# Flamingo cross-attention loop: location groups of 8, 7 and 17 pairs, chunks of 4, 4, 7, 8 and 9, and the large encoder sum three additions later

## The chip, the cores and the metric

The kernel runs on one core of one Trainium2 chip. The metric is the device time of one execution in microseconds. The kernel before takes 1412.65 us, the median of three runs (1410.39 to 1415.2 us).

## The reference

The reference is a block of four stages on 16 batches of 64 tokens with 512 features: a recurrent attention decoder, a mixture of experts, an attention stage and a second mixture. Only the first stage is touched. It runs 64 steps, one for each token position, and each step needs the result of the step before. Cut to what the change touches, a step is

```python
f = conv(alpha, conv_w)                       # location features of the last step's weights
e = va . tanh(enc_proj + (s @ Wa_s.T)[:, None, :] + f @ Wa_f.T + ba)
alpha_new = softmax(where(mask, e, -1e30))    # over 64 context positions
g = alpha_new @ hbatch
y = tanh(g @ L_gy_w.T + L_gy_b + s @ L_sy.T) @ L_yy_w.T + L_yy_b
ig, fg, cg, og = split(tgt @ L_ys.T + s @ L_ss.T + g @ L_gs_w.T + L_gs_b)
c_next = sig(fg) * c + sig(ig) * tanh(cg);  s_next = sig(og) * tanh(c_next)
```

So the argument of the tanh is a sum of three things: the encoder's projection, which is fixed; the location term, which is known once the last step's weights `alpha` are; and the state's term `s @ Wa_s.T`, which comes last, since `s` is the last thing that a step makes.

## The kernel before

**Layout.** The 64 context positions are handled as 32 pairs: partitions 0 to 63 hold the 64 attention channels of one position, partitions 64 to 127 those of its neighbour. A pair has 16 columns, one for each batch, so the whole argument is a tile of 128 x 512. `GROUPS` (L28) cuts the 32 pairs into three location groups, each with a PSUM bank of its own (`loc`, L264); `CHUNKS` (L30) cuts the same 32 pairs into five chunks for the addition of the state, the tanh and the scores.

**A step.** The loop is a hardware loop of 32 passes, and each pass holds two steps, so the first step of a pass has the loop's branch ahead of it and the second has not. The four engines each have their own copy of the loop and meet through semaphores.

- TensorE multiplies the location weights with the last `alpha` for all pairs (`locations`, L1070, two matmuls for a pair) near the end of the step before, signalling each of the three groups when it is done. When the state arrives it computes the state's term `SW` (L1093), then for each chunk waits for its tanh and makes the scores with `va` (L1099; two matmuls for a pair, 64 in a step).
- VectorE holds the order that matters here (the rows from L496 on). `encoder_location(n)` (L486) reads a location group from PSUM, scales it and adds the fixed encoder term into `encloc`. It is one instruction (L489) over 16 columns for each pair in the group. `add_state(n)` (L507, the instruction is L510) adds the state's term to the columns of chunk n and writes `pact`. Group 0 is summed in the step before, in the shadow of the gates. Groups 1 and 2 are summed inside the step: group 1 after the new state is written, and group 2 after the second addition.
- `note` and `noted` are VectorE's waits on itself: an instruction that reads what another VectorE instruction wrote waits on the counter `dchain` until that one has finished.
- ScalarE takes the tanh of each chunk (L918) when its addition is done, later the exponential of the scores (L920), the gates (L923) and the cell (L925).

After the last score matmul of a step, VectorE takes the maximum over the positions (L528, `nmax`), and the rest of the step follows: exponential, normalisation, the new `alpha`, the context vector, the gates, the new state. Engines run their instructions in the order of the code.

Of the kernel before, what the change touches and what calls it, by code (L numbers as in the profile page):

```python
# [24 lines left out]
KWP = KW + 2 * PAD  # L25
NU = T // 2

GROUPS = [(0, 8), (8, 22), (22, 32)]  # L28

CHUNKS = [(0, 4), (4, 11), (11, 18), (18, 25), (25, 32)]  # L30
WTOP = 8192.0
E = 16
G, R, HD = 8, 4, 16
# [62 lines left out]

def build(nc, a, out):
    _, where = constants()
    with ExitStack() as ctx:
        def sb(name, shape, dt=F32):  # L100
# [9 lines left out]


        const = sb("const", [P, sum(n for _, n in where.values())])

        def cn(name, rows=P):
            at, n = where[name]
            return const[0:rows, at:at + n]
# [147 lines left out]
        def loc(u0, u1):  # L264

            n = max(n for n in range(3) if u0 >= GROUPS[n][0])
            return bank[(0, 7, 2)[n]][:, (u0 - GROUPS[n][0]) * B:(u1 - GROUPS[n][0]) * B]

# [109 lines left out]
        def _(v):  # L378
# [107 lines left out]
            def encoder_location(n):  # L486

                u0, u1 = GROUPS[n]
                return v.scalar_tensor_tensor(encloc[:, u0 * B:u1 * B], loc(u0, u1), wback[:, 0:1], enc[:, u0 * B:u1 * B],  # L489
                                              ALU.mult, ALU.add)  # L490
# [5 lines left out]
            with v.Fori(0, L // 2) as l2:  # L496
                for l in (2 * l2, 2 * l2 + 1):
                    k = [0]

                    def note(ins):  # L500
                        k[0] += 1
                        ins.then_inc(s["dchain"], 1)

                    def noted(back=0):
                        v.wait_ge(s["dchain"], base + l * PER + k[0] - back)

                    def add_state(n):  # L507
                        u0, u1 = CHUNKS[n]
                        sl = slice(u0 * B, u1 * B)
                        v.tensor_tensor(pact[:, sl].rearrange("p (u b) -> p u b", b=B),  # L510
                                        encloc[:, sl].rearrange("p (u b) -> p u b", b=B),
                                        SW.unsqueeze(1).broadcast_to([P, u1 - u0, B]), ALU.add).then_inc(s["pact_rdy"], 1)

                    v.wait_ge(s["loc_b"], l + 1)
                    note(encoder_location(1))
                    v.wait_ge(s["sw_rdy"], l + 1)
                    noted(1)
                    add_state(0)
                    noted()
                    add_state(1)  # L520
                    v.wait_ge(s["loc_c"], l + 1)
                    note(encoder_location(2))
                    add_state(2)
                    noted()
                    add_state(3)
                    add_state(4)
                    v.wait_ge(s["eb_rdy"], l + 1)
                    v.tensor_reduce(nmax[:, :], EB[0:B, 0:T], AX.X, ALU.max, negate=True).then_inc(s["nmax_rdy"], 1)  # L528
                    v.wait_ge(s["p_rdy"], l + 1)
                    note(v.reciprocal(rinv[:, :], SE))  # L530
                    noted()
                    v.tensor_scalar(dn[:, :], cn("spread", B), rinv[:, 0:1], PSCALE, ALU.mult, ALU.mult).then_inc(s["d_rdy"], 1)

                    v.wait_ge(s["at_rdy"], l + 1)
                    v.wait_ge(s["ahist_rdy"], l + 1)
                    v.tensor_copy(al2[:, 0, :], AT[:, 0:2 * B]).then_inc(s["al_rdy"], 1)  # L536
                    v.wait_ge(s["al_rdy"], 2 * l + 1)
                    v.tensor_tensor(al2[:, 1, :], AT[:, 0:2 * B], al2[:, 0, :], ALU.subtract).then_inc(s["al_rdy"], 1)
                    v.wait_ge(s["gt_rdy"], l + 1)
                    v.tensor_reduce(gsum[:, :, :], GT.rearrange("p q s b -> p q b s"), AX.X, ALU.add).then_inc(s["gs_rdy"], 1)  # L540
                    v.wait_ge(s["loc_a"], l + 2)
                    note(encoder_location(0))

                    v.wait_ge(s["tg_rdy"], l + 1)
                    v.scalar_tensor_tensor(la[UP, :], tg[0:HS, 0, :], 1.0, tg[0:HS, 1, :], ALU.add, ALU.mult)
                    note(v.scalar_tensor_tensor(lb[UP, :], tg[UP, 0, :], 1.0, c2[UP, :], ALU.add, ALU.mult))
                    noted()
                    v.scalar_tensor_tensor(c2[UP, :], lb[UP, :], 0.5, la[UP, :], ALU.mult, ALU.add).then_inc(s["c2_rdy"], 1)
                    note(v.tensor_scalar(og[UP, :], tg[UP, 1, :], 1.0, PSCALE, ALU.add, ALU.mult))
                    noted()  # L550
                    v.wait_ge(s["tc_rdy"], l + 1)
                    v.wait_ge(s["shist_rdy"], l + 1)
                    v.tensor_tensor(sst[UP, :], og[UP, :], tc[UP, :], ALU.mult)
                    note(v.tensor_tensor(s2[UP, :], og[UP, :], tc[UP, :], ALU.mult))
                    noted()
                    v.tensor_tensor(sst[0:HS, :], s2[UP, :], sst[UP, :], ALU.subtract).then_inc(s["s_rdy"], 1)
                    assert k[0] == PER
# [330 lines left out]
        def _(c):  # L888
# [25 lines left out]
            with c.Fori(0, L // 2) as l2:  # L914
                for l in (2 * l2, 2 * l2 + 1):
                    for n, (u0, u1) in enumerate(CHUNKS):
                        c.wait_ge(s["pact_rdy"], len(CHUNKS) * l + n + 1)
                        c.activation(th[:, u0 * B:u1 * B], pact[:, u0 * B:u1 * B], ACT.Tanh).then_inc(s["th_rdy"], 1)  # L918
# [104 lines left out]
        def _(t):  # L1023
# [43 lines left out]
            t.wait_ge(s["toep_rest"], 1)  # L1067
            FIRST = [u0 for u0, _ in GROUPS]

# [10 lines left out]

            U0 = GROUPS[0][1]
            (_, U1), (_, U2) = GROUPS[:2]

            t.wait_ge(s["alT_rdy"], 1)
# [3 lines left out]
            with t.Fori(0, L // 2) as l2:  # L1088
                for l in (2 * l2, 2 * l2 + 1):
# [5 lines left out]
                    t.matmul(EB[0:B, 0:T], ident[0:B, 0:B], maskb[:, :], start=True, stop=False)  # L1095
                    for n, (u0, u1) in enumerate(CHUNKS):
                        t.wait_ge(s["th_rdy"], len(CHUNKS) * l + n + 1)
                        for u in range(u0, u1):
# [285 lines left out]
```

## Time and profile before

| | us |
|---|---|
| median of three runs | 1412.65 |
| the profiled execution's own time | 1411.32 |
| span of the profiled execution | 1409.5 |
| the loop, first maximum to last (63 steps between them) | 60.7 to 578.3 |
| PE busy in the span | 1107.3 |
| DVE busy in the span | 642.0 |
| ACT busy in the span | 366.9 |

The span runs from the first instruction to the last; the execution's own time is 1.8 us longer than it. PE is TensorE's matmuls, PEld its weight loads, DVE VectorE, ACT ScalarE, POOL GpSimd. In a timeline a row gives the start, the duration, the engine, the line, the operation, the tiles (out<-in), the shapes and how many instructions were merged into the row; in brackets stands the idle time before it and what ended it. When a row merges several, its duration is the time that they cover together.

### The profile page before, as it was taken

How to read it: one execution, taken by the hardware profiler on the slowest of the kernel's cores; microseconds unless marked ns; L12 is line 12 of the kernel's file. 1: busy time of each engine (PE TensorE's matmuls, PEld its weight loads, DVE VectorE, ACT ScalarE, POOL GpSimd, SP SyncE). 2: the span in 40 equal slices, each digit the busy share in tenths (PEclk: the TensorE clock that was granted, in tenths of full speed). 3: DMA queues.
4: the chain of work that ended last, by engine and by line, in shares of the span. 5: the costliest groups of instructions: out<-in, count | busy, mean ns of one | idle time of the engine just before them, and what ended most of it. 6: DMA issues, size and time to landing. Idle time of an engine off the chain costs nothing.

```text
span 1409.5 us, 37093 instructions
## 1 busy us (share of the span) xinstructions
PE 1107.3 (79%) x14151; PEld 732.0 (52%) x14151; DVE 642.0 (46%) x2253; ACT 366.9 (26%) x1198; POOL 224.3 (16%) x423
## 2 busy tenths in 40 slices
PE   3877777777777777878799999995067758888887
PEld 1576767767676776633344444442033333456543
DVE  5655555555545555347322222222658875412235
ACT  2322222222222222110122222221067730133310
POOL 0000000000000000004111111113732301122222
PEclk7755555555555555579999999998579989999999
DMA  7000000000000000111499999995600020389963
GB/s 195 20 0 0 0 0 0 0 0 0 0 0 0 0 0 0 45 60 46 172 332 361 355 359 357 358 355 171 173 1 0 0 104 23 102 300 309 310 222 113
DMA packets 63857, 170.67 MB, mean 121 GB/s; under 512 B 7957, under 2 KB 24213, under 8 KB 57174
## 3 DMA queue, kind: packets, MB, share of 16 engines
q1 hardware_dynamic: 53750, 137.30, 27.2%
q0 software_dynamic: 10080, 33.04, 7.9%
q8 instruction: 13, 0.21, 0.1%
q14 instruction: 14, 0.11, 0.0%
HBM read 143.54 MB, written 26.77 MB: 121 GB/s over the span
## 4 chain that ended last, share of the span: by engine, by line
PE 52%; DVE 20%; ACT 9%; DMA 7%; issue 7%; POOL 3%; SPq 2%; DVEq 1%; ACTq 0%; POOLq 0%
PE bank L1229 12%; PE bank L1099 9%; PE bank L1243 6%; DMA region<-in_w 5%; PE bank L1120 4%; PE bank L1170 4%; PE bank L1187 3%; POOL hid L847 2%; PE bank L1110 2%; ACT pact L992 2%; PE bank L1076 2%; ACT prob L920 2%; ACT tg L923 1%; PE bank L1222 1%; DMA work<-hid_d,tli 1%
## 5 line engine op out<-in xcount | busy, mean ns | idle before, releaser
L1229 PE MATMUL bank<-region,work 128*128 128x512 f32 (+1 forms) x624 | 234.7, 520 | 20.3 <-DMA region<-in_w 19.2
L1229 PEld LDWEIGHTS bank<-region,work 128*128 128x128 f32 x624 | 114.6, 194 | 100.5 <-issue 77.3
L1099 PE MATMUL bank<-va,th 128*16 128x2 f32 x4096 | 126.3, 167 | 28.8 <-ACT th L918 28.8
L695 DVE SCALAR_TENSOR_TENSOR ga<-gth,bank 128x256 f32<-128x256 f32 (+1 forms) x78 | 28.7, 368 | 261.9 <-ACT gth L961 261.9
L1099 PEld LDWEIGHTS bank<-va,th 128*16 128x16 f32 x4096 | 119.2, 103 | 47.4 <-ACT th L918 45.8
L1076 PE MATMUL bank<-al,region 128*128 128x16 f16 x2080 | 115.9, 175 | 19.8 <-DVE al L536 18.9
L840 POOL DMA_INDIRECT work<-hid_d,tli x78 | 74.2, 951 | 342.6 <-PE bank L1222 310.3
L1243 PE MATMUL bank<-region,zT 128*128 128x512 f32 x250 | 120.8, 596 | 0.9 <-DVE zT L702 0.9
L1076 PEld LDWEIGHTS bank<-al,region 128*128 128x128 f16 x2080 | 105.5, 104 | 29.1 <-DVE al L536 27.3
L1078 PE MATMUL bank<-al,region 128*128 128x16 f16 x2080 | 106.7, 174 | 0.0
L1078 PEld LDWEIGHTS bank<-al,region 128*128 128x128 f16 x2080 | 102.2, 104 | 0.0
L918 ACT ACTIVATE th<-pact 128x112 f32<-128x112 f32 (+1 forms) x320 | 73.3, 281 | 108.1 <-DVE pact L510 108.1
L1030 PE MATMUL bank<-const,hid 128*128 128x128 f32 x128 | 26.6, 375 | 80.1 <-DVE hid L418 78.4
L1170 PE MATMUL bank<-region,hidT 128*128 128x512 f32 x192 | 86.7, 594 | 1.3 <-DMA region<-in_s 1.3
L961 ACT ACTIVATE gth<-bank 128x256 f32<-128x256 f32 (+1 forms) x78 | 26.7, 342 | 208.9 <-PE bank L1229 208.9
L489 DVE SCALAR_TENSOR_TENSOR encloc<-bank,wback,enc 128x128 f32<-128x128 f32 (+2 forms) x193 | 75.8, 393 | 9.2 <-issue 7.2
L1243 PEld LDWEIGHTS bank<-region,zT 128*128 128x128 f32 x250 | 47.6, 191 | 47.5 <-issue 44.5
L966 ACT ACTIVATE work<-bank 128x512 f32<-128x512 f32 x78 | 46.6, 598 | 88.0 <-PE bank L1243 84.7
L1222 PEld LDWEIGHTS bank<-const,work 128*128 128x128 f32 x312 | 39.6, 145 | 55.0 <-issue 36.0
L923 ACT ACTIVATE tg<-gsum,tscale 128x32 f32<-128x32 f32 x64 | 20.6, 321 | 179.9 <-DVE gsum L540 179.9
L1030 PEld LDWEIGHTS bank<-const,hid 128*128 128x128 f32 x128 | 20.3, 194 | 88.2 <-DVE hid L418 83.2
L510 DVE TENSOR_TENSOR pact<-encloc,bank 128x112 f32<-128x112 f32 (+1 forms) x320 | 65.3, 253 | 0.2 <-PE bank L1093 0.2
(223 smaller groups left out, 1675.1 us busy)
## 6 DMA issues: line engine op xcount, KB each, us to landing
region<-in_w SPq DMA_DIRECT2D x47, 1024.0 KB, 6.8
region<-in_w SPq DMA_DIRECT2D x78, 512.0 KB, 7.9
y_d<-work SPq DMA_DIRECT2D x78, 256.0 KB, 5.2
region<-in_w SPq DMA_DIRECT2D x31, 256.0 KB, 6.2
hid_d<-hid SPq DMA_DIRECT2D x16, 256.0 KB, 2.6
region<-in_s SPq DMA_DIRECT2D x3, 1024.0 KB, 4.8
xres<-in_x SPq DMA_DIRECT2D x8, 256.0 KB, 4.2
region<-comb_d SPq DMA_DIRECT2D x2, 1024.0 KB, 10.5
```

The source lines that it names most:

```text
L489: return v.scalar_tensor_tensor(encloc[:, u0 * B:u1 * B], loc(u0, u1), wback[:, 0:1], enc[:, u0 * B:u1 * B], ALU.mult, ALU.add)
L510: v.tensor_tensor(pact[:, sl].rearrange("p (u b) -> p u b", b=B), encloc[:, sl].rearrange("p (u b) -> p u b", b=B), SW.unsqueeze(1).broadc ...
L840: g.indirect_dma_start(out=xg[b % 2][:, :], out_offset=None, in_=hd[m], in_offset=bass.IndirectOffsetOnAxis(ap=tli[:, b:b + 1], axis=0)).t ...
L918: c.activation(th[:, u0 * B:u1 * B], pact[:, u0 * B:u1 * B], ACT.Tanh).then_inc(s["th_rdy"], 1)
L1076: ins = t.matmul(dst, toep[:, w], al2[:, 0, 0:B], start=(u in FIRST), stop=False)
L1078: ins = t.matmul(dst, toep[:, w], al2[:, 1, 0:B], start=False, stop=(u + 1 in FIRST or u == NU - 1))
L1099: ins = t.matmul(EB[0:B, 2 * u:2 * u + 2], th[:, u * B:(u + 1) * B], va2[:, :], start=False, stop=(u == NU - 1))
L1120: ins = t.matmul(GT[:, q, 0:2, 2 * j:2 * j + 2], cwh[:, k, j, q * P:(q + 1) * P], al2[:, :, B + 2 * j:B + 2 * j + 2], start=(k == 0), stop ...
L1170: ins = t.matmul(bank[p_][:, :], hidT[:, c, i * P:(i + 1) * P], wbuf1[3][:, c, :], start=(c == 0), stop=(c == HC - 1))
L1222: ins = t.transpose(bank[b.par][:, c * P:(c + 1) * P], xg[b.par][:, c * P:(c + 1) * P], ident)
L1229: ins = t.matmul(bank[2 + b.par][:, 0:2 * I], xgT[b.par][:, c, :], wbuf1[b.slot][:, c, 0:2 * I], start=(c == 0), stop=(c == HC - 1))
L1243: ins = t.matmul(bank[5][:, :], zT[b.par][:, c, :], wbuf2[b.slot][:, c, :], start=(c == 0), stop=(c == IC - 1))
```

## The change

Two tables and the order of two additions are changed. The location groups, 8, 14 and 10 pairs before, are 8, 7 and 17; the chunks, 4, 7, 7, 7 and 7 pairs before, are 4, 4, 7, 8 and 9. On VectorE the second addition no longer waits for the sum of group 1, the third does, and the sum of group 2 stands behind the third addition, with the wait for it directly behind it, ahead of the fourth. TensorE's matmuls are as many as before; those of pairs 15 to 21 go to the third group's bank.

```diff
-GROUPS = [(0, 8), (8, 22), (22, 32)]
-
-CHUNKS = [(0, 4), (4, 11), (11, 18), (18, 25), (25, 32)]
+GROUPS = [(0, 8), (8, 15), (15, 32)]
+
+CHUNKS = [(0, 4), (4, 8), (8, 15), (15, 23), (23, 32)]
...
                     add_state(0)
+                    add_state(1)
                     noted()
-                    add_state(1)
+                    add_state(2)
                     v.wait_ge(s["loc_c"], l + 1)
                     note(encoder_location(2))
-                    add_state(2)
                     noted()
                     add_state(3)
                     add_state(4)
```

On VectorE, from the sum of group 1 to the last addition of a step, before (`encloc` is the sum of encoder and location term, `pact` the argument of the tanh, `dchain` VectorE's counter of its own finished instructions):

```order
L489 SCALAR_TENSOR_TENSOR encloc<-bank,wback,enc 128x224 [waits loc_b]
L505 ISA [waits sw_rdy]
L510 TENSOR_TENSOR pact<-encloc,bank 128x64 [waits dchain]
L505 REGISTER_ALU
L510 TENSOR_TENSOR pact<-encloc,bank 128x112 [waits dchain]
L489 SCALAR_TENSOR_TENSOR encloc<-bank,wback,enc 128x160 [waits loc_c]
L510 TENSOR_TENSOR pact<-encloc,bank 128x112
```

and, at the same place, after:

```order
L489 SCALAR_TENSOR_TENSOR encloc<-bank,wback,enc 128x112 [waits loc_b]
L505 ISA [waits sw_rdy]
L510 TENSOR_TENSOR pact<-encloc,bank 128x64 [waits dchain]
L510 TENSOR_TENSOR pact<-encloc,bank 128x64
L505 REGISTER_ALU
L510 TENSOR_TENSOR pact<-encloc,bank 128x112 [waits dchain]
L489 SCALAR_TENSOR_TENSOR encloc<-bank,wback,enc 128x272 [waits loc_c]
L505 REGISTER_ALU
L510 TENSOR_TENSOR pact<-encloc,bank 128x128 [waits dchain]
L510 TENSOR_TENSOR pact<-encloc,bank 128x144
```

The first sum shrinks from 224 to 112 columns. The second grows from 160 to 272, stands behind three additions in place of two, and the addition behind it now waits for its end; before, the addition behind it touched only columns of group 1 and had no wait.

On TensorE, the score matmuls of a step (L1099, by chunk; the register instruction L1097 between them belongs to the wait for the chunk's tanh):

```order
+L1099 MATMUL bank<-va,th 16x2 x4
+L1097 REGISTER_ALU
 L1099 MATMUL bank<-va,th 16x2 x7
 L1097 REGISTER_ALU
-L1099 MATMUL bank<-va,th 16x2 x7
-L1097 REGISTER_ALU
-L1099 MATMUL bank<-va,th 16x2 x7
-L1097 REGISTER_ALU
-L1099 MATMUL bank<-va,th 16x2 x7
+L1099 MATMUL bank<-va,th 16x2 x8
+L1097 REGISTER_ALU
+L1099 MATMUL bank<-va,th 16x2 x9
```

The first chunk, ahead of these rows, is 4 pairs in both. The count is of pairs; the trace has two matmuls for each.

## Rows read from the trace of the kernel before

**Rows 1.** The page: its head, and the chain's shares by engine.

```profile
span 1409.5 us, 37093 instructions
PE 52%; DVE 20%; ACT 9%; DMA 7%; issue 7%; POOL 3%; SPq 2%; DVEq 1%; ACTq 0%; POOLq 0%
```

**Rows 2.** The loop as one window: length, PE, PEld, DVE, ACT, POOL, clock, DMA.

```profile
53.20:577.00 523.80, 409.56 (x11249) 367.09 (x11248) 268.56 (x1332) 129.12 (x572) 39.18 (x191) 0.51 0.00 0
```

**Rows 3.** Groups by shape in the loop: count, busy us, mean ns.

```profile
L510 DVE TENSOR_TENSOR pact<-encloc,bank 128x112 f32<-128x112 f32 x256 | 56.7, 263 | 0.0
L489 DVE SCALAR_TENSOR_TENSOR encloc<-bank,wback,enc 128x224 f32<-128x224 f32 x64 | 28.8, 451 | 8.6 <-issue 7.2 <-PE bank L1078 0.3
L489 DVE SCALAR_TENSOR_TENSOR encloc<-bank,wback,enc 128x160 f32<-128x160 f32 x64 | 24.1, 377 | 0.0
L489 DVE SCALAR_TENSOR_TENSOR encloc<-bank,wback,enc 128x128 f32<-128x128 f32 x64 | 22.5, 351 | 0.7 <-PE bank L1078 0.7
L510 DVE TENSOR_TENSOR pact<-encloc,bank 128x64 f32<-128x64 f32 x64 | 13.8, 216 | 0.2 <-PE bank L1093 0.2
L918 ACT ACTIVATE th<-pact 128x112 f32<-128x112 f32 x256 | 61.7, 288 | 11.2 <-DVE pact L510 11.2
L918 ACT ACTIVATE th<-pact 128x64 f32<-128x64 f32 x64 | 16.4, 256 | 96.9 <-DVE pact L510 96.9
```

**Rows 4.** VectorE's timeline, a pass's first step, ahead of its first addition.

```profile
303.65 0.17 DVE L554 TENSOR_TENSOR s<-og,tc 64x16 f32<-64x16 f32 x1
303.85 0.17 DVE L556 TENSOR_TENSOR sst<-s,sst 64x16 f16<-64x16 f32 x1
304.25 0.45 DVE L489 SCALAR_TENSOR_TENSOR encloc<-bank,wback,enc 128x224 f32<-128x224 f32 x1 [0.23 <-issue]
```

**Rows 5.** VectorE's timeline, same step, first to third addition.

```profile
304.62 0.39 DVE L510 TENSOR_TENSOR pact<-encloc,bank 128x64 f32<-128x64 f32 x2
304.93 0.38 DVE L489 SCALAR_TENSOR_TENSOR encloc<-bank,wback,enc 128x160 f32<-128x160 f32 x1
305.23 0.26 DVE L510 TENSOR_TENSOR pact<-encloc,bank 128x112 f32<-128x112 f32 x1
```

**Rows 6.** VectorE's timeline, the pass's second step, to its first addition.

```profile
312.35 0.45 DVE L489 SCALAR_TENSOR_TENSOR encloc<-bank,wback,enc 128x224 f32<-128x224 f32 x1
312.76 0.22 DVE L510 TENSOR_TENSOR pact<-encloc,bank 128x64 f32<-128x64 f32 x1
```

**Rows 7.** TensorE's timeline, the state's term in both steps.

```profile
304.08 0.25 PE L1093 MATMUL bank<-sst,ws 128*128 128x16 f16 x3 [0.60 <-DVE sst L556]
312.38 0.25 PE L1093 MATMUL bank<-sst,ws 128*128 128x16 f16 x3 [0.60 <-DVE sst L556]
```

**Rows 8.** ScalarE's timeline, first step, tanh of chunks 0 and 2.

```profile
304.87 0.26 ACT L918 ACTIVATE th<-pact 128x64 f32<-128x64 f32 x1 [1.40 <-DVE pact L510]
305.52 0.30 ACT L918 ACTIVATE th<-pact 128x112 f32<-128x112 f32 x1 [0.18 <-DVE pact L510]
```

**Rows 9.** TensorE's weight loads for the scores, first step, three windows.

```profile
305.17 0.21 PEld L1099 LDWEIGHTS bank<-va,th 128*16 128x16 f32 x5 [0.79 <-ACT th L918]
305.87 0.31 PEld L1099 LDWEIGHTS bank<-va,th 128*16 128x16 f32 x9
305.88 0.51 PEld L1099 LDWEIGHTS bank<-va,th 128*16 128x16 f32 x16
```

**Rows 10.** The chain that ended last: start, us, what.

```profile
298.89 0.23 DVE nmax L528
305.18 1.99 PE bank L1099 x64
307.19 0.22 DVE nmax L528
315.33 0.22 DVE nmax L528
```

**Rows 11.** Line L528: count, duration, first and last start.

```profile
L528 DVE TENSOR_REDUCE nmax<-bank x64: 211/213/214, 60.7 to 578.3; 16x1 f32<-16x64 f32 x64
```

## The prediction

> **What bounds the kernel now.** I read the page first: the span is 1409.5 us, and of the chain that ended last PE has 52% and DVE 20% [rows 1]. The reader should see that no engine fills it; work is handed from one to the other. The loop is 523.8 us of this, and the change touches nothing else. In it PE is busy for 410 us, DVE for 269 and ACT for 129, and the granted clock is 0.51, the lower of its two levels, 1.2 GHz [rows 2]. Line L528, one instruction in each step, has 64 rows from 60.7 to 578.3 us [rows 11], so a step takes 517.6 / 63 = 8.22 us; two neighbouring steps take 298.89 to 307.19 and 307.19 to 315.33, that is 8.30 and 8.14 [rows 10]. So what the change does in a step counts 64 times, as long as it moves `nmax`, on which the rest of the step hangs.
>
> Then the timelines of one pass, from the new state to `nmax`. I set 0 at the first addition.
>
> First step. The sum of group 1 (224 columns) starts at 304.25, the addition at 304.62 [rows 4, 5]. The state's term is done on PE at 304.08 + 0.25 = 304.33 [rows 7], 0.29 earlier, so it is the sum that holds the addition. Second step: the sum starts at 312.35, the addition at 312.76 [rows 6]; the state's term is done at 312.63 [rows 7], only 0.13 earlier. There the spacing from sum to addition is 0.41, not the 0.37 of the first step, so the engine could have gone on sooner: the addition waits for the state's term, and 0.13 us is what that signal and the wait's register work cost.
>
> Behind the addition (at 0): second addition 0.13 (both cover 0.39, and one of 112 columns takes 0.26), sum of group 2 at 0.31, third addition at 0.61 [rows 5], its tanh at 0.90 [rows 8], its scores at 1.25 [rows 9], `nmax` at 2.57 in either step [rows 5, 6, 10]. Score matmuls start every 0.027 us: 16 weight loads cover 0.51 and 5 cover 0.21, and 0.30 / 11 is 0.027 [rows 9]. The first chunk starts at 0.55; 22 matmuls for chunks 0 and 1 end their turn at 0.55 + 22 x 0.027 + 0.02 = 1.16, and chunk 2 starts at 1.25. So PE waits 0.09 us for the third tanh, and from there 42 matmuls run without a break. The line that ends last is: sum of group 2, third addition, its tanh, 42 matmuls.
>
> **The change part by part.**
>
> *The smaller first sum.* From 160 to 224 columns the spacing to the next instruction rises from 0.30 to 0.37 [rows 4, 5], 0.0011 us a column. With 112 columns fewer the first step's addition comes 0.125 us earlier. The state's term would allow it at 304.33 + 0.13 = 304.46, 0.16 earlier, so 0.125 stands. In the second step the addition waits for the state already: 0. Gain 0.125 us in 32 steps.
>
> *The order behind it.* Second addition at 0.13; third, without a sum ahead, at 0.26 (a 64-column addition to the next takes 0.13); the 17-pair sum at 0.26 + 0.18 = 0.44 (a 112-column addition to the next is 0.31 - 0.13). Scores of chunks 0 to 2, 30 matmuls, run from 0.55 to 1.37; their tanhs are in time, as the third's comes at 0.26 + 0.29 = 0.55 and its scores may start at 0.90, when PE is still in chunk 1 (to 0.99).
>
> *The larger second sum.* No row has 272 columns. Means are 377 ns for 160 columns and 451 for 224 [rows 3]; 48 columns more at 74 / 64 ns give 507. Bounds: not under the 451 of the smaller one, not over 451 x 272 / 224 = 548. I take 0.505, as 128 to 224 columns (351 to 451) gives 501 and the steeper pair 507. It ends at 0.945.
>
> *The added wait.* The fourth addition now reads what this sum writes and must wait for its end. What such a wait costs: L554 starts at 303.65, takes 0.17, and L556, which waits for it, starts at 303.85, 0.03 behind its end [rows 4]. So the fourth addition starts at 0.98. Queued behind it are the fifth and `nmax`; ScalarE waits for both additions, and PE for ScalarE. From addition to tanh is 0.29, from tanh to scores 0.35 (third chunk: 0.61, 0.90, 1.25). 16 more columns add 0.016 (64 to 112 costs 216 to 263 ns) and 0.011 (256 to 288 ns) [rows 3]. Scores of chunk 3 start at 0.98 + 0.306 + 0.361 = 1.65; PE has been idle since 1.37, 0.28 us in place of 0.09.
>
> The Trainium skill (VectorE: DVE Perf Modes, the section on the TRN2 errata) gives a vector operation from PSUM 120 cycles and one for each column, at 0.96 GHz; for 272 columns that is an estimate of 0.41 us, and 0.36 for 224. The spacing rows agree with that (0.37), the durations (0.45) are longer: the figure is what the next independent instruction waits, not a dependent one. By it the fourth addition would start at 0.85, and the change would be near zero; that is rival three, priced below from rows.
>
> *The end of a step.* In place of 42 matmuls 34 follow, 8 x 0.027 = 0.214 less: `nmax` at 1.65 + (2.57 - 1.25) - 0.214 = 2.755, that is 0.18 later, counted from the addition. The fifth chunk does not bind: its tanh can start at 1.50 and its scores at 1.87, and PE is ready at 1.65 + 0.43 = 2.08.
>
> *What costs nothing.* The matmuls of pairs 15 to 21 in another bank: same count, and the group signals arrive before the state does (VectorE shows no long wait for L1078, 0.3 us in all [rows 3]). ScalarE's widths: it idles between chunks.
>
> Sum: 32 x (0.18 - 0.125) + 32 x 0.18 = 1.8 + 5.8 = 7.6 us. On the profiled execution's 1411.32 us that is 1418.9; this execution is 1.33 us under the median of the runs, 1412.65, so I forecast 1420.3. With the sum of group 2 at 451 ns 3.5 us less (64 x 0.055), 1416.8; at 548, 2.7 us more, 1423.0.
>
> **The rivals.**
>
> 1. *The large sum hides and PE runs through (faster).* If scores of chunk 3 were ready by 1.37, 64 matmuls would run without a break from 0.55: `nmax` at 0.55 + 22 x 0.027 + 1.32 = 2.46, 0.11 earlier than now. 32 x (0.11 + 0.125) + 32 x 0.11 = 11.0 us, to 1401.7. For it: PE's waiting is the only thing at stake, and the third chunk's wait does vanish. Against: 0.28 us would have to disappear from a chain of which each link has a row. It decides as soon as the fourth addition starts by 0.70.
> 2. *The second step gains too.* If the sum, not the state, holds the addition there as well, 32 x 0.125 = 4.0 us come off: 1416.3. For it: 0.41 against 0.37 is a small difference to read a cause from.
> 3. *The fourth addition goes by spacing, not by the end of the sum.* Spacing at 272 columns is 0.37 + 48 x 0.0011 = 0.42, so it would start at 0.86, 0.12 earlier: 64 x 0.12 = 7.7 us off, 1412.6. Against: L556 behind L554.
> 4. *The smaller sum brings nothing* because something else holds the first step's addition: 4.0 us more, 1424.3. The sum starts late there (304.25, behind the branch), so the state's signal and the register work may be as late as it.
>
> **How the numbers follow.** Forecast 0.77; rivals 0.04, 0.06, 0.06 and 0.07 in this order. A measurement of this kernel tells about 0.3%, 4.2 us, from no change: 1408.4 to 1416.9. Slower: the forecast, less 0.02 at its lower edge, and rival four, 0.82. Same: rivals two and three and those 0.02, 0.14. Faster: rival one, 0.04. The range takes the bounds of the large sum, rival two and rival four with the spread of the runs, 1415 to 1425; rivals one and three are left out.
>
> **What would show it.** In the changed profile: sum of 112 columns to the first addition 0.24 in the first step of a pass, still about 0.40 in the second; the 272-column sum near 505 ns; the fourth addition 0.03 behind its end, 0.98 from the first; PE's weight loads broken before chunk 3 for 0.28 us and nowhere else; steps of 8.36 and 8.32 us in place of 8.30 and 8.14. Wrong if the fourth addition starts before the sum ends, if scores run unbroken, or if the second step's addition moves.

## The result and the profile after

The changed kernel takes 1421.11 us, the median of six runs (1419.89 to 1425.61), against 1411.44 us for the kernel before in its six (1407.02 to 1415.2). The ratio is 1.0073, with a 95% interval from 1.005 to 1.0097: it is slower, by something between 7 and 14 us. The forecast was 1420.3 us, in a range of 1415 to 1425, and slower with a chance of 0.82.

First the page of the changed kernel, its head and the shares of the chain by engine, which answer [rows 1]:

```profile
span 1422.7 us, 37093 instructions
PE 48%; DVE 23%; ACT 8%; DMA 8%; issue 7%; POOL 3%; SPq 2%; DVEq 1%; ACTq 0%; POOLq 0%
```

PE's share of the chain fell from 52% to 48%, DVE's rose from 20% to 23%. This profiled execution took 1424.55 us, 3.4 us above the median of its runs. The loop as one window (length, PE, PEld, DVE, ACT, POOL, clock, DMA), as in [rows 2], and the maximum over the positions (count, duration, first and last start), as in [rows 11]:

```profile
53.20:587.00 533.80, 414.36 (x11291) 368.09 (x11290) 275.92 (x1333) 129.41 (x572) 39.01 (x191) 0.51 0.00 0
L528 DVE TENSOR_REDUCE nmax<-bank x64: 211/213/213, 60.7 to 586.8; 16x1 f32<-16x64 f32 x64
```

The clock is 0.51 as before. From the first maximum to the last it is 526.1 us in place of 517.6: the loop lost 8.5 us in 63 steps, 0.135 us in each. That length is the best measure here. It is the same work in each step and hardly varies, whereas the program behind it, which no kernel of this study touches, takes 831.2 us from the last maximum to the end of the span before, 835.9 in this execution, and between 829.0 and 838.4 in the seven kernels below. So of the 13.2 us between the two spans 4.7 us are that spread and not the change.

VectorE's timeline in the first step of a pass, from the sum of group 1 to the fourth addition; it answers [rows 4, 5]:

```profile
308.22 0.33 DVE L489 SCALAR_TENSOR_TENSOR encloc<-bank,wback,enc 128x112 f32<-128x112 f32 x1 [0.23 <-issue]
308.47 0.52 DVE L510 TENSOR_TENSOR pact<-encloc,bank 128x64 f32<-128x64 f32 x3
308.91 0.49 DVE L489 SCALAR_TENSOR_TENSOR encloc<-bank,wback,enc 128x272 f32<-128x272 f32 x1
309.44 0.29 DVE L510 TENSOR_TENSOR pact<-encloc,bank 128x128 f32<-128x128 f32 x1
```

The three additions at the head now run one behind the other, from 308.47. The 272-column sum starts at 308.91 and ends at 309.40, and the fourth addition follows at 309.44, 0.04 behind its end: this is the added wait. Then ScalarE's tanh of chunks 3 and 4 and PE's weight loads from chunk 3 on (what [rows 8, 9] show for the third chunk):

```profile
309.76 0.54 ACT L918 ACTIVATE th<-pact 128x128 f32<-128x128 f32 x2 [0.44 <-DVE pact L510]
310.12 0.37 PEld L1099 LDWEIGHTS bank<-va,th 128*16 128x16 f32 x11 [0.22 <-ACT th L918]
```

Both rows have idle time in brackets: ScalarE stood still for 0.44 us until this addition (0.18 at the third chunk before), PE's loads for 0.22 until this tanh (none shown before). PE's bracket counts from the end of the last load, and one load takes 0.10 us. From start to start the two loads are 0.33 us apart, where the others follow every 0.027, so PE loses 0.30 us here; before, it lost 0.10 ahead of the third chunk. The chain of waits says the same (start, us, what; it answers [rows 10]):

```profile
308.99 0.42 DVE encloc L489
309.44 0.30 DVE pact L510
309.76 0.32 ACT th L918
310.12 1.08 PE bank L1099 x34
311.23 0.22 DVE nmax L528
```

Before, one piece of the chain was 64 score matmuls, 1.99 us. Now only the last 34 are on it, and ahead of them stand the large sum, the fourth addition and its tanh.

In the second step of the pass (VectorE, then the state's term on PE in both steps; [rows 6, 7] before):

```profile
316.38 0.33 DVE L489 SCALAR_TENSOR_TENSOR encloc<-bank,wback,enc 128x112 f32<-128x112 f32 x1
316.79 0.22 DVE L510 TENSOR_TENSOR pact<-encloc,bank 128x64 f32<-128x64 f32 x1
308.04 0.25 PE L1093 MATMUL bank<-sst,ws 128*128 128x16 f16 x3 [0.60 <-DVE sst L556]
316.41 0.25 PE L1093 MATMUL bank<-sst,ws 128*128 128x16 f16 x3 [0.60 <-DVE sst L556]
```

From the sum to the addition it is 0.41 us as before, though the sum has half the columns: the addition comes 316.79 - 316.66 = 0.13 behind the state's term, as before. In the first step the spacing fell from 0.37 to 0.25.

### The profile page after: what moved, and what is told of

It reads as the page before. It is cut to its first block, busy times and chain, and to the rows that moved or that the text cites. A ratio compares the mean times of both kernels' runs of the same rounds, so it can differ in the third digit from the quotient of the medians.

```text
span 1422.7 us, 37093 instructions
## 1 busy us (share of the span) xinstructions
PE 1117.7 (79%) x14151; PEld 736.4 (52%) x14151; DVE 649.1 (46%) x2253; ACT 367.3 (26%) x1198; POOL 223.8 (16%) x423
## 4 chain that ended last, share of the span: by engine, by line
PE 48%; DVE 23%; ACT 8%; DMA 8%; issue 7%; POOL 3%; SPq 2%; DVEq 1%; ACTq 0%; POOLq 0%
PE bank L1229 13%; PE bank L1243 6%; DMA region<-in_w 5%; PE bank L1099 5%; PE bank L1170 4%; PE bank L1120 4%; DVE pact L510 3%; DVE encloc L489 3%; PE bank L1187 3%; POOL hid L847 2%; PE bank L1110 2%; PE bank L1076 2%; ACT pact L992 2%; ACT prob L920 2%; ACT tg L923 1%
## 5 line engine op out<-in xcount | busy, mean ns | idle before, releaser
L1229 PE MATMUL bank<-region,work 128*128 128x512 f32 (+1 forms) x624 | 238.8, 528 | 17.6 <-DMA region<-in_w 16.6
L1099 PE MATMUL bank<-va,th 128*16 128x2 f32 x4096 | 129.9, 167 | 34.0 <-ACT th L918 25.4
L1099 PEld LDWEIGHTS bank<-va,th 128*16 128x16 f32 x4096 | 118.9, 103 | 56.6 <-ACT th L918 56.6
L918 ACT ACTIVATE th<-pact 128x64 f32<-128x64 f32 (+3 forms) x320 | 73.4, 284 | 121.2 <-DVE pact L510 121.2
L510 DVE TENSOR_TENSOR pact<-encloc,bank 128x64 f32<-128x64 f32 (+3 forms) x320 | 65.9, 255 | 5.0 <-PE bank L1093 0.5
```

The costliest lines, as they stand in the source:

```text
L1099: ins = t.matmul(EB[0:B, 2 * u:2 * u + 2], th[:, u * B:(u + 1) * B], va2[:, :], start=False, stop=(u == NU - 1))
L1229: ins = t.matmul(bank[2 + b.par][:, 0:2 * I], xgT[b.par][:, c, :], wbuf1[b.slot][:, c, 0:2 * I], start=(c == 0), stop=(c == HC - 1))
```

## The experiments

In the profiles of all kernels the loop is measured from the first `nmax` to the last.

| kernel | loop, us | against before | median, us (runs) | ratio to before, 95% |
|---|---|---|---|---|
| before | 517.6 | | 1411.44 (6) | |
| the change | 526.1 | +8.5 | 1421.11 (6) | 1.0073 (1.005 to 1.0097) |
| order_only | 513.4 | -4.2 | 1406.96 (10) | 0.9978 (0.9962 to 0.9993) |
| sizes_only | 528.1 | +10.5 | 1423.01 (4) | 1.0082 (1.0052 to 1.0111) |
| no_wait_for_large_sum | 517.9 | +0.3 | 1409.60 (10) | 0.9997 (0.9981 to 1.0013) |
| addition_under_sum | 508.2 | -9.4 | 1398.99 (6) | 0.9924 (0.9903 to 0.9946) |
| balanced_13 | 512.4 | -5.2 | 1403.71 (5) | 0.9961 (0.994 to 0.9983) |
| large_sum_split | 526.0 | +8.4 | 1417.34 (4) | 1.0056 (1.0038 to 1.0074) |
| small_sum_late | 548.1 | +30.5 | 1442.59 (1) | |

The change's ratio is to the median of 1411.44 us. Those of the experiments are to runs of the kernel before on their own chip (medians 1410.2 us for the first four, 1409.28 for the last three). The first edit below is against the kernel before, all others are against the changed kernel.

My theory was that the size of the late sum makes the change slow and not its place. The first rival was that the place, with its wait, does; a second, that the wait alone does.

**The order alone.** Groups and chunks of the kernel before.

```diff
                     add_state(0)
                     noted()
                     add_state(1)
+                    add_state(2)
                     v.wait_ge(s["loc_c"], l + 1)
                     note(encoder_location(2))
-                    add_state(2)
                     noted()
                     add_state(3)
```

> Groups 8, 14 and 10 and chunks 4, 7, 7, 7, 7 as before; only the order of the change: the sum of group 2 (10 pairs) behind the third addition, and the wait for it ahead of the fourth. My theory, that the size of the late sum and not its place makes the change slow: third addition 0.31 us behind the first, the 160-column sum from 0.49 to 0.87, fourth addition at 0.90, scores of chunk 3 at 1.54, when PE has just done 36 matmuls (0.55 + 36 x 0.027 + 0.02 = 1.53). So nearly no stall, nmax 0.08 us earlier than before in each step, 64 x 0.08 = 5 us: about 1406.5. Rival, that the late place with a wait behind it costs by itself: the sum of the change costs 0.19 us in a step wherever it is, and this kernel would be 6 to 12 us slower than before, 1418 to 1423.

VectorE, first step of a pass: second and third addition, the sum of group 2, the fourth addition; and the maximum's line:

```profile
301.15 0.45 DVE L510 TENSOR_TENSOR pact<-encloc,bank 128x112 f32<-128x112 f32 x2
301.51 0.38 DVE L489 SCALAR_TENSOR_TENSOR encloc<-bank,wback,enc 128x160 f32<-128x160 f32 x1
301.93 0.27 DVE L510 TENSOR_TENSOR pact<-encloc,bank 128x112 f32<-128x112 f32 x1
L528 DVE TENSOR_REDUCE nmax<-bank x64: 210/211/213, 59.0 to 572.4; 16x1 f32<-16x64 f32 x64
```

The first addition of this step is at 301.03. The 160-column sum starts 0.48 behind it and the fourth addition 0.90, as reckoned. The loop is 4.2 us shorter than before, a little less than the 5 expected. So the place and the wait behind it are no loss with this sum; they are a gain. The first rival falls.

**The sizes alone.** Groups and chunks of the change, the large sum back behind the second addition.

```diff
                     add_state(0)
                     add_state(1)
-                    noted()
-                    add_state(2)
                     v.wait_ge(s["loc_c"], l + 1)
                     note(encoder_location(2))
+                    noted(1)
+                    add_state(2)
                     noted()
                     add_state(3)
```

> Groups 8, 7, 17 and chunks 4, 4, 7, 8, 9 as in the change; the sum of group 2 back in its old place behind the second addition. My theory: the 17-pair sum then holds the third addition (at 0.25 + 0.42 = 0.67), its scores start at 1.32 in place of 0.98 and 48 matmuls follow: nmax at 2.80 from the first addition, 0.04 later than in the changed kernel and 0.24 later than before; 64 x 0.24 less 32 x 0.12 for the first addition is 11 us: about 1422.5. Rival, that the place is at fault: 0.12 us in 32 steps is gained and nothing is lost, 1407.7.

VectorE's first step (first addition at 308.80), the loads of chunk 2, the maximum:

```profile
309.06 0.50 DVE L489 SCALAR_TENSOR_TENSOR encloc<-bank,wback,enc 128x272 f32<-128x272 f32 x1
309.47 0.26 DVE L510 TENSOR_TENSOR pact<-encloc,bank 128x112 f32<-128x112 f32 x1
310.11 0.26 PEld L1099 LDWEIGHTS bank<-va,th 128*16 128x16 f32 x7 [0.26 <-ACT th L918]
L528 DVE TENSOR_REDUCE nmax<-bank x64: 211/213/213, 60.1 to 588.2; 16x1 f32<-16x64 f32 x64
```

The third addition now starts at 0.67, since the 272-column sum holds the engine for 0.41 ahead of it, and PE's loads stand still for 0.26 us before chunk 2. The loop is 10.5 us longer than before. With the order that the change gave up, its sizes are 2 us worse than with its own: the loss is the sizes'. In the new order they cost 526.1 - 513.4 = 12.7 us, in the old one 10.5. The two halves do not simply add up, -4.2 and +10.5 against +8.5 together, as each moves the link that ends last.

**The wait alone.** The fourth and the fifth addition read the fixed encoder term, without the location term of pairs 15 to 31.

```diff
-                                        encloc[:, sl].rearrange("p (u b) -> p u b", b=B),
+                                        (encloc if n < 3 else enc)[:, sl].rearrange("p (u b) -> p u b", b=B),
...
                     note(encoder_location(2))
-                    noted()
                     add_state(3)
```

> The changed kernel, but the fourth and the fifth addition read the fixed encoder term in place of its sum with the location term, so they need not wait for the 17-pair sum; the location term of pairs 15 to 31 is left out of the scores. What the wait alone is worth. My theory: the addition follows the sum at 0.86 in place of 0.98, the next scores start at 1.53 in place of 1.65, the loop is 64 x 0.12 = 7.5 us shorter than the changed kernel's: about 1413.5, near the kernel before. Rival, that the sum holds the engine to its end, wait or not: no difference to the changed kernel, 1421.

```profile
304.10 0.50 DVE L489 SCALAR_TENSOR_TENSOR encloc<-bank,wback,enc 128x272 f32<-128x272 f32 x1
304.51 0.28 DVE L510 TENSOR_TENSOR pact<-enc,bank 128x128 f32<-128x128 f32 x1
L527 DVE TENSOR_REDUCE nmax<-bank x64: 210/212/213, 59.6 to 577.5; 16x1 f32<-16x64 f32 x64
```

In VectorE's rows the sum starts at 304.10 and takes 0.50 us; the addition starts at 304.51, 0.09 before the sum's end. In the changed kernel it started 0.04 after it. The loop is 8.2 us shorter than the changed kernel's, where 7.5 was expected, and as long as that of the kernel before. (The median, 1409.6, is 4 us under the 1413.5 that was worked out from the changed kernel's median; the loop is the closer measure.) So the sum does not by itself hold the engine to its end, as the rival had it, and the wait is worth 0.13 us in a step, about all that the change lost; but without it the large sum still leaves nothing of the gain that the smaller first sum and the order bring.

**An addition under the sum.** The 13-pair sum is late as in the change, and an addition that does not need it stands behind it.

```diff
-GROUPS = [(0, 8), (8, 15), (15, 32)]
+GROUPS = [(0, 8), (8, 19), (19, 32)]
-CHUNKS = [(0, 4), (4, 8), (8, 15), (15, 23), (23, 32)]
+CHUNKS = [(0, 3), (3, 8), (8, 15), (15, 19), (19, 24), (24, 32)]
...
                     note(encoder_location(2))
-                    noted()
                     add_state(3)
+                    noted()
                     add_state(4)
+                    add_state(5)
```

> Groups 8, 11 and 13, six chunks of 3, 5, 7, 4, 5 and 8 pairs: the 13-pair sum stands behind the third addition as in the change, but the fourth addition (4 pairs of group 1) does not need it and runs under its latency; the fifth waits for it. My theory: scores start at 0.52 in place of 0.55, PE never waits for a tanh from there, 64 matmuls in a row, nmax 0.14 us earlier than before in each step, and the first addition 0.05 earlier in each first step: 64 x 0.14 + 32 x 0.05 = 10.5 us, about 1401. Rival one, that each further chunk costs PE or ScalarE a start of its own (0.05 us or more in a step): 3 us less gain, 1404 or above. Rival two, that PE's break is no loss because something else holds nmax: no difference to before, 1411.5.

VectorE's rows from the sum on, the chain's piece of score matmuls, and the maximum, which is L529 here:

```profile
299.02 0.43 DVE L489 SCALAR_TENSOR_TENSOR encloc<-bank,wback,enc 128x208 f32<-128x208 f32 x1
299.37 0.36 DVE L510 TENSOR_TENSOR pact<-encloc,bank 128x64 f32<-128x64 f32 x2
299.11 1.90 PE bank L1100 x64
L529 DVE TENSOR_REDUCE nmax<-bank x64: 210/212/214, 59.0 to 567.2; 16x1 f32<-16x64 f32 x64
```

The sum runs from 299.02 to 299.45; the fourth addition starts inside it at 299.37. The chain again holds all 64 score matmuls in one piece, 1.90 us from 299.11 on, 0.09 less than the 1.99 before, which is the wait for the third tanh that [rows 10] had in it. The loop is 9.4 us shorter than before, the kernel 0.8% faster (1398.99 us, ratio 0.9924): a version that beats both. A gain of 10.5 was expected; `nmax` came 0.12 us earlier and not 0.14. On average over the first steps PE started at 0.52 behind the first addition, as expected, and `nmax` came at 2.44, not 2.43. PE does not run quite without a wait: its first chunk is six matmuls, and the load that opens the second chunk follows 0.045 us behind the one ahead of it, in place of 0.027. That is most of what is missing. Rival one, 0.05 us or more for a further chunk, falls, and with it rival two.

**The cut alone.** The order of the change untouched, only the two tables differ.

```diff
-GROUPS = [(0, 8), (8, 15), (15, 32)]
+GROUPS = [(0, 8), (8, 19), (19, 32)]
-CHUNKS = [(0, 4), (4, 8), (8, 15), (15, 23), (23, 32)]
+CHUNKS = [(0, 4), (4, 8), (8, 19), (19, 25), (25, 32)]
```

> The order of the change, untouched, with groups 8, 11 and 13 and chunks 4, 4, 11, 6 and 7: only the cut differs. PE has 38 matmuls to run before chunk 3 in place of 30, and the late sum has 208 columns in place of 272. My theory: the third addition (176 columns) at 0.26, the sum at 0.50 to 0.93, the fourth addition at 0.97 as in the changed kernel, scores of chunk 3 at 1.63, when PE has just done its 38 matmuls at 1.59; 26 follow: nmax about 0.07 earlier than before in each step and the first addition 0.05 earlier in each first step, 6 us: 1405. Against the kernel with an addition under the sum that tells what the wait for the sum still costs, 4 us. Rival, that the wait makes the break whatever the cut: 0.28 us of break stays and it is no faster than before, 1411 or above.

```profile
301.72 0.43 DVE L489 SCALAR_TENSOR_TENSOR encloc<-bank,wback,enc 128x208 f32<-128x208 f32 x1
302.18 0.43 DVE L510 TENSOR_TENSOR pact<-encloc,bank 128x96 f32<-128x96 f32 x2
301.77 1.93 PE bank L1099 x64
L528 DVE TENSOR_REDUCE nmax<-bank x64: 210/212/214, 59.7 to 572.1; 16x1 f32<-16x64 f32 x64
```

In VectorE's rows the sum runs from 301.72 to 302.15 and the fourth addition follows at 302.18, behind its end as in the change, 0.97 behind the first addition at 301.21, at the same moment as in the change. Yet the loop is 5.2 us shorter than before, where 6 was expected: PE had 38 matmuls to go on with, not 30. The added wait is not a loss in itself; it is one when PE has run dry before it ends. Nor is it the sum's length by itself that loses: the 208 columns end 0.94 us behind the first addition, the 272 of the change 0.93. What differs is the pairs that stand ahead of the wait, 19 against 15, and, less, the width of the chunk behind it, 6 pairs against 8.

The chain's piece of score matmuls (the row of L1099) shows how little is left: all 64 are in one piece, 1.93 us. PE's loads run on at 0.027 us from the third chunk to the fourth, where the wait stands. Their one break is ahead of the 11-pair third chunk, 0.05 us, which the expectation had not. The kernel above is a further 4.2 us ahead, the size that was expected, but not for the cause that was expected: the wait costs nothing here. PE starts 0.56 behind the first addition here (301.77 - 301.21) and 0.53 there (299.11 - 298.58), since the first chunk there has 3 pairs and not 4, and the piece of 64 is 1.90 us there and not 1.93. These two make 0.06 us in a step.

**The large sum cut in two.** The change with two instructions of 8 and 9 pairs in place of one of 17. Not shown: `encoder_location` takes the pairs as an argument, and the count of notes in a step is 8 in place of 7.

```diff
-                    note(encoder_location(2))
-                    noted()
+                    note(encoder_location(2, CHUNKS[3]))
+                    note(encoder_location(2, CHUNKS[4]))
+                    noted(1)
                     add_state(3)
+                    noted()
                     add_state(4)
```

> The changed kernel with its 17-pair sum cut in two instructions, 8 and 9 pairs, one behind the other in the same place; the fourth addition waits for the first alone, the fifth for the second. My theory: the wait goes, since the first sum ends at 0.44 + 0.35 = 0.79, but the second holds the engine until 0.44 + 0.26 + 0.28 = 0.98, the very time at which the wait had ended; no difference to the changed kernel within 1 us, 1420.5. Rival, that the wait for the long sum is the cost and a cut hides it: the fourth addition at 0.85 as where it did not wait at all, 7 to 8 us less, 1413.

```profile
308.72 0.62 DVE L489 SCALAR_TENSOR_TENSOR encloc<-bank,wback,enc 128x128 f32<-128x128 f32 x2
309.26 0.28 DVE L510 TENSOR_TENSOR pact<-encloc,bank 128x128 f32<-128x128 f32 x1
L530 DVE TENSOR_REDUCE nmax<-bank x64: 211/213/213, 60.6 to 586.6; 16x1 f32<-16x64 f32 x64
```

Both halves take VectorE from 308.72 on, and the fourth addition starts at 309.26, before the second half's end at 309.34: it no longer waits for an end. But it starts 0.54 behind the first half's start, and in the change it started 309.44 - 308.91 = 0.53 behind that of the whole sum. The loop is as long as the changed kernel's, 526.0. So what counts is when VectorE gets to the addition; taking the wait away put a second instruction in its place, and the two hold VectorE for 0.54 us where the one, without a wait behind it, held it for 0.41. The median of its four runs, 1417.34, lies 3.8 us under the change's, where at most 1 was expected and the loop explains 0.1; the rest of the program was 6.9 us shorter in the profiled execution (829.0 against 835.9), with the same code.

**What holds the first addition.** The 7-pair sum moved from ahead of the first addition to behind the second.

```diff
-                    v.wait_ge(s["loc_b"], l + 1)
-                    note(encoder_location(1))
                     v.wait_ge(s["sw_rdy"], l + 1)
-                    noted(1)
+                    noted()
                     add_state(0)
                     add_state(1)
+                    v.wait_ge(s["loc_b"], l + 1)
+                    note(encoder_location(1))
                     noted()
```

> The changed kernel with the 7-pair sum of group 1 moved from ahead of the first addition to behind the second, so nothing but the state's term stands before the first addition. What holds it in each step. My theory: the first addition comes 0.135 us behind the end of the state's term in both steps; in the first step of a pass that is 0.04 us sooner than in the changed kernel (0.18), in the second no sooner. The rest gets later: third addition at 0.62, the large sum to 1.30, scores of chunk 3 at 2.00, nmax 0.35 later than in the changed kernel, 21 us in all, 1442. Rival, that the sum held it in the second step too: there the addition would come under 0.135 behind the state's term, 0.1 us sooner, and some 3 us less would be lost.

The state's term on PE and the first two additions on VectorE, in the first step and the second, then the maximum:

```profile
317.87 0.25 PE L1093 MATMUL bank<-sst,ws 128*128 128x16 f16 x3 [0.60 <-DVE sst L556]
318.25 0.35 DVE L510 TENSOR_TENSOR pact<-encloc,bank 128x64 f32<-128x64 f32 x2 [0.44 <-PE bank L1093]
326.57 0.25 PE L1093 MATMUL bank<-sst,ws 128*128 128x16 f16 x3 [0.60 <-DVE sst L556]
326.95 0.35 DVE L510 TENSOR_TENSOR pact<-encloc,bank 128x64 f32<-128x64 f32 x2 [0.44 <-PE bank L1093]
L528 DVE TENSOR_REDUCE nmax<-bank x64: 212/213/214, 60.4 to 608.5; 16x1 f32<-16x64 f32 x64
```

The bracket of the additions now names L1093, the state's term. In the first step it ends at 317.87 + 0.25 = 318.12 and the addition starts at 318.25; in the second 326.82 and 326.95: 0.13 in both. So in the second step no sum held the addition, before or after the change, and a smaller one could bring nothing there. The loop is 22.0 us longer than the change's, 21 were expected. This kernel has one run, so its median has no interval; the reading rests on the rows.

## Why the prediction came out as it did

The time lies in the range and the direction is the forecast one. That it lies 0.8 us from the forecast is in part luck: the difference is 9.7 us where 7.6 was forecast, and six runs put the kernel before 1.2 us lower than the three that the forecast started from. By its steps:

- **The smaller first sum, 0.125 us in the first step of a pass, 0 in the second.** The spacing went from 0.37 to 0.25 and stayed at 0.41. Measured on more digits than the rows have, the gain is 0.117. Rival four (nothing gained) and rival two (a gain in both) fall; the last experiment shows why the second step gives nothing.
- **The size of the 17-pair sum, 0.505 us.** Its mean is 494 ns in the groups by shape of the loop (count, busy us, mean ns), which answer [rows 3]:

```profile
L489 DVE SCALAR_TENSOR_TENSOR encloc<-bank,wback,enc 128x272 f32<-128x272 f32 x64 | 31.6, 494 | 0.0
L489 DVE SCALAR_TENSOR_TENSOR encloc<-bank,wback,enc 128x112 f32<-128x112 f32 x64 | 21.4, 334 | 8.4 <-issue 7.2 <-DVE encloc L489 0.2
L510 DVE TENSOR_TENSOR pact<-encloc,bank 128x128 f32<-128x128 f32 x64 | 18.4, 287 | 2.2
```

  From 224 to 272 columns it rose by 43 ns and not by the 54 that were taken. The steeper pair, 160 to 224, was the wrong one to lean on; 128 to 224 gave 501, nearer, and still too long. The sum's row has no idle time before it (0.0), so the group signals came in time, as said under what costs nothing.
- **The wait, 0.03 behind the sum's end, fourth addition at 0.98.** 0.04 and 0.97 in the rows. Rival three, the addition by spacing, falls here: it has a kernel of its own, the one without the wait, and there the addition starts at 0.85.
- **The Trainium skill's figure** (VectorE: DVE Perf Modes, the section on the TRN2 errata), by which a 272-column operation from PSUM takes an estimated 0.41 us: the trace agrees where the next instruction does not depend on it, 304.51 - 304.10 = 0.41 without the wait and 309.47 - 309.06 = 0.41 with the sizes alone. Where it depends, it is 0.53.
- **Scores of chunk 3 at 1.65.** 310.12 - 308.47 = 1.65. Two misses of 0.01 cancel in it: the fourth addition came at 0.97 in place of 0.98, and its tanh 0.32 behind it (309.76 - 309.44) in place of 0.306. PE's break is 0.30 us where 0.28 was forecast.
- **The end of a step, `nmax` 0.18 later from the first addition.** This term was too small: 311.23 - 308.47 = 2.76 against 2.57 is 0.19. I had built 2.755 from rows of two decimals and rounded once more, and the sum of the forecast, 32 x 0.055 + 32 x 0.18, is 7.5 and not 7.6. With 0.19 and 0.12 the sum is 32 x 0.07 + 32 x 0.19 = 8.3 us, near the 8.5 that the loop lost. On average over the loop the two steps are 8.37 and 8.33 us long, where 8.36 and 8.32 were forecast.
- **Rival one, PE runs through.** It named its condition, a fourth addition by 0.70. The change does not meet it; the kernel with an addition under the sum reaches a nearly unbroken PE by another way, by giving PE more to do until then and VectorE something to do in the wait.

What stays open is the part of the medians' difference, 9.7 us, that the loop's 8.5 does not cover. It is inside the interval and of the size by which the program behind the loop varied from kernel to kernel with the same code.

## What to carry to other kernels

In a chain that is handed from engine to engine, count how much work the last engine has in hand when the next hand-over is due: here 30 matmuls of 0.027 us ahead of the wait made the loss, and 38, with the fourth addition at the same 0.97, made a gain. In these runs an instruction of VectorE has two prices, its spacing to an independent successor and its whole length to a dependent one (0.41 and 0.53 us for the 272-column sum). Put something independent behind a long one before you cut it: the two halves held the engine for 0.54. And before shortening what stands ahead of a wait, look which of two things ends last there in every variant of the step, as half of the steps gained nothing.

## What the runs showed that I had not expected

The two steps of a pass differ by the loop's branch, 8.30 against 8.14 us before [rows 10], and I had taken that for a fixed price. With the small sum moved away from behind the branch both steps are 8.70 us long (326.95 - 318.25 from the first to the second, and 548.1 / 63 on average): there the branch runs beside PE's computation of the state's term, as both additions come 0.13 behind that term, and costs nothing. Its price in the other kernels is that the sum behind it starts late.
